# Macaron block on eight cores: where the experts' products stand while they are split in two

## The chip, the cores and the metric

The kernel runs on all 8 cores of one Trainium2 chip. Each core takes one of the eight sequences (512 tokens of width 128) and the same weights; no core talks to another. The time is the device time of the slowest core, in microseconds (us), median of the runs. In the profile TensorE is PE (weight loads PEld), VectorE DVE, ScalarE ACT, GpSimd POOL, and SP issues most DMAs.

## The reference, cut to what matters

```python
def _L0_ffn_ref(x, w_router, w_gating, w_gate, w_up, w_down):   # E, F = 8, 512, width 128
    ...                                              # cw: one weight per token and expert
    g = jnp.einsum('bsh,ehf->ebsf', x, w_gate)
    u = jnp.einsum('bsh,ehf->ebsf', x, w_up)
    h = jax.nn.silu(g) * u
    expert_out = jnp.einsum('ebsf,efh->ebsh', h, w_down)
    return jnp.einsum('ebsh,bse->bsh', expert_out, cw)

x = x + 0.5 * _L0_ffn_ref(_layernorm(x), ...)
x = x + _L0_attn_ref(_layernorm(x), ...)             # 16 heads, causal, with a line bias
x = x + 0.5 * _L0_ffn_ref(_layernorm(x), ...)
```

## The kernel before

Every core runs three stages in turn: a layer of experts (about the first 97 us of the trace), the attention (to about 165 us) and the second layer of experts. A fp32 operand of a matmul is split in a high part, its value rounded to the matmul's fp32r type, and a low part, the rest: full minus high. A product takes three matmuls: high by high, low by high, high by low (`product`, L982 to L985).

A layer takes its eight experts one after the other, and an expert in four chunks of 128 hidden columns. Chunks are counted through both layers as `q = 4 n + f` for turn n (0 to 15) and chunk f (0 to 3): layer 0 has q 0 to 31, layer 1 has q 32 to 63. For each chunk:

- PE, `gate_up(n, f)`: six matmuls of 128x512, three into a bank of `G` and three into a bank of `U`. Three pairs of banks take turns, so chunk q reuses those of q-3.
- ACT, `silu(n, f)`, L521: silu of the G bank into `s_buf` in SBUF.
- DVE, `multiply(n, f)`, L722: U bank times `s_buf` into `h_buf` in SBUF (two buffers).
- ACT, `high_part`, L528, for chunks f = 1, 2, 3; DVE, `high_part`, L730, for f = 0: `h_buf` rounded into `h_hi`.
- POOL, `low_part`, L412: `h_buf` minus `h_hi` into `h_lo`.
- PE, `down(n, f)`: three matmuls into a bank of `O`. It is issued three chunks behind (`LAG = 3`): after `gate_up` of chunk q comes `down` of chunk q-3.

The very last chunk of a layer is done in halves, on DVE alone (`finish_chunk`, L740 to L749).

Each engine works through its own list in the order in which it is written, and waits at semaphores. Beside the chunks stand, at fixed places: the next expert's weights, in three parts (gate, up, down): rounded on ACT (`high_weights`, L544) after the silu of f = 0, 1 and 3, and their low parts on DVE (`low_weights`, L774) after the multiply of the same chunks; `weigh` (L760) of the expert before after the multiply of f = 2, and `add` (L768) after that of f = 3; the router's softmax in the first chunks (`softmaxes`, L700 to L702, `expert_weights`, L706 to L710, then `weight_rows`, L715, after chunk f = 1 of the second expert). These rows go to DRAM and come back spread over all partitions (`spread_weights`: 16 KB out, eight transfers of 256 KB in), and `weigh` waits for them. In layer 0 the same SP queue then loads the attention's weights, and only behind them the fifth expert's (`load_later(4)`). The last expert's chunks of layer 0 carry `projection_weights` (L779, L780) and `output_weights` (L784 to L791) on DVE.

These waits matter most. PE, in `gate_up` and `down`:

```python
if q >= len(G):                                  # three banks of each
    pe.wait_ge(h_done, q - len(G) + 1)           # gate_up(q): multiply(q - 3) is done
...
pe.wait_ge(done, count)                          # down(q): low_part(q) is done
```

The order within a chunk, on ACT and on DVE:

```python
silu(n, f)                                       # ACT
if split_after(n, f) is not None:
    high_weights(n + 1, split_after(n, f))       # waits for the load
if f and not last_chunk(n, f):
    high_part(n, f)                              # waits for multiply(n, f)
```

Of the kernel before, what the change touches and what calls it, by code (L numbers as in the profile page):

```python
# [29 lines left out]
def macaron_block(nc, x, wqkv, bqkv, w1p, w2p, scale, wout, bout, w_router, w_gating, w_gate, w_up, w_down, out):  # L30
# [27 lines left out]
    with ExitStack() as ctx:  # L58
# [76 lines left out]
        h_buf = carve(2 * BANK, a=2)  # L135
# [48 lines left out]
        w_part = sem("w_part")  # L184
        gu_done = sem("gu_done")
# [132 lines left out]
        def _(sp):  # L318
# [24 lines left out]
            def load_later(n):  # L343
                sp.wait_ge(w_part, PARTS * fresh(n - 2))
                load_expert(n)
# [40 lines left out]
        def _(pool):  # L386
# [22 lines left out]
            def low_part(n, f):  # L409
                q = n * FC + f  # L410
                pool.wait_ge(hi_done, q + 1)
                nc.gpsimd.tensor_tensor(h_lo[:, f, :], h_buf[:, f % 2, :], h_hi[:, f, :].bitcast(F32),  # L412
                                        ALU.subtract).then_inc(lo_done, 1)
# [29 lines left out]
            for n in range(NE):  # L443
                for f in range(FC):
                    if not last_chunk(n, f):
                        low_part(n, f)
                    constants(n * FC + f - FC)
# [37 lines left out]
            for n in range(NE, TURNS):  # L485
                for f in range(FC):
                    if not last_chunk(n, f):
                        low_part(n, f)

        @block.scalar  # L490
        def _(act):
# [31 lines left out]
            def high_part(n, f):  # L523
                q = n * FC + f
                act.wait_ge(h_done, q + 1)
                if q >= FC:
                    act.wait_ge(down_done, q - (FC - 1))
                nc.scalar.copy(h_hi[:, f, :], h_buf[:, f % 2, :]).then_inc(hi_done, 1)  # L528

            def experts(layer):  # L530
                for n in range(NE * layer, NE * (layer + 1)):
                    for f in range(FC):
                        silu(n, f)
                        if split_after(n, f) is not None:
                            high_weights(n + 1, split_after(n, f))
                        if f and not last_chunk(n, f):
                            high_part(n, f)
# [99 lines left out]
        def _(dve):  # L637
# [79 lines left out]
            def multiply(n, f):  # L717
                q = n * FC + f
                dve.wait_ge(silu_done, q + 1)
                if q >= 2:  # L720
                    dve.wait_ge(lo_done, q - 1)
                nc.vector.tensor_tensor(h_buf[:, f % 2, :], U[buffer(n, f)], s_buf[:, f % 2, :], ALU.mult).then_inc(h_done, 1)  # L722

            def high_part(n, f):

                q = n * FC + f
                dve.wait_ge(h_done, q + 1)
                if q >= FC:
                    dve.wait_ge(down_done, q - (FC - 1))
                nc.vector.tensor_copy(h_hi[:, f, :], h_buf[:, f % 2, :]).then_inc(hi_done, 1)  # L730

            def finish_chunk(n, f):
# [3 lines left out]
                h, hi, lo = h_buf[:, f % 2, :], h_hi[:, f, :], h_lo[:, f, :]  # L736
                dve.wait_ge(lo_done, q - 1)
                for cols, (silu_in, h_out, _, _, count) in zip(HALVES, counts):
                    dve.wait_ge(silu_in, count)
                    nc.vector.tensor_tensor(h[:, cols], U[buffer(n, f)][:, cols], s_buf[:, f % 2, cols],  # L740
# [53 lines left out]
            def experts(layer):  # L794
                first, final = NE * layer, NE * (layer + 1) - 1
                for n in range(first, final + 1):
                    for f in range(FC):
# [4 lines left out]
                        if f == 0:  # L802
                            high_part(n, f)
# [13 lines left out]
                        if split_after(n, f) is not None:  # L817
                            low_weights(n + 1, split_after(n, f))
                        if n == NE - 1 and f == 0:
# [35 lines left out]
            first_low(2)  # L855
# [125 lines left out]
        def _(pe):  # L981
# [30 lines left out]
            def gate_up(n, f):  # L1012
# [3 lines left out]
                if q >= len(G):  # L1016
                    pe.wait_ge(h_done, q - len(G) + 1)
# [7 lines left out]
            def down(n, f):  # L1025
                q = n * FC + f
                if f == 0:
                    pe.wait_ge(w_part, PARTS * fresh(n))
# [13 lines left out]
            def experts(layer):  # L1042
                first, end = NE * layer, NE * (layer + 1)
                router(layer)
                for n in range(first, end):
                    pe.wait_ge(w_part, PARTS * fresh(n) - 1)
# [228 lines left out]
```

## Time and profile before

| | |
|---|---|
| time, median of 3 runs | 247.73 us (247.54 to 255.82) |
| span of the profiled execution, slowest core (core 7) | 246.3 us |
| spans of the eight cores | 239.7 to 246.3 us |
| PE busy | 221.7 us (90%) |
| DVE busy | 178.6 us (73%) |
| ACT busy | 130.0 us (53%) |
| POOL busy | 117.4 us (48%) |
| layer 0, attention, layer 1 | 0 to 97, 97 to 165, 165 to 246 us |

The span runs from the first to the last instruction of that execution. Its device time of its own isn't given beside the three runs; the median is 1.4 us above the span, and what lies around the span is taken as that. A busy PE isn't a PE at its peak: matmuls overlap, and a matmul of 128x512 that lasts 0.40 us is followed by the next after 0.23 us.

### The profile page before, as it was taken

The numbers are of one execution on the slowest core, as the hardware profiler recorded it, in microseconds if no ns is written. First come the engines' busy times: TensorE is split into PE (matmuls) and PEld (weight loads), VectorE is DVE, ScalarE is ACT, GpSimd is POOL, SyncE is SP. The second block draws the span as 40 slices with busy tenths as digits, with TensorE's granted clock in tenths as the row PEclk, the third lists the DMA queues.
The fourth block names the chain that finished last, engine by engine and source line by source line (L and its number), as shares of the span: only waits on it lengthen the run. The fifth ranks groups of instructions, "written<-read, shape, count | busy, mean of one in ns | idle before, by whom it ended". The sixth has DMA issues, their size and how long they took to land.

```text
span 246.3 us, 3468 instructions; the slowest of 8 cores (239.7 to 246.3 us)
## 1 busy us (share of the span) xinstructions
PE 221.7 (90%) x1114; PEld 154.6 (63%) x1114; DVE 178.6 (73%) x460; ACT 130.0 (53%) x227; POOL 117.4 (48%) x129
## 2 busy tenths in 40 slices
PE   7398999429999979895999999999999999999994
PEld 2176888317888856463666453554678777888872
DVE  3567788048889897798679995266477588899764
ACT  2474755046766541163558677611666477667540
POOL 3106968228988740054003434400167478788750
PEclk9999999957999997999999999999999999999999
DMA  4644178713140260000000000000000762430001
GB/s 119 180 128 128 25 183 226 214 53 96 36 128 0 60 196 1 3 0 0 3 2 2 1 4 1 3 0 0 0 3 4 284 241 75 128 129 0 3 0 43
DMA packets 16386, 16.63 MB, mean 67 GB/s; under 512 B 1904, under 2 KB 10736, under 8 KB 16368
## 3 DMA queue, kind: packets, MB, share of 16 engines
q1 hardware_dynamic: 16096, 16.27, 22.2%
q8 instruction: 9, 0.15, 0.3%
q10 hardware_dynamic: 272, 0.13, 0.2%
q14 instruction: 9, 0.07, 0.1%
HBM read 16.07 MB, written 0.29 MB: 66 GB/s over the span
## 4 chain that ended last, share of the span: by engine, by line
PE 58%; DVE 17%; DMA 8%; issue 5%; SPq 5%; ACT 4%; POOL 1%; DVEq 0%; ACTq 0%
PE psum L983 14%; PE psum L984 13%; PE psum L985 13%; DMA w_raw<-in_L_ffn_w_down 7%; PE psum L1135 5%; PE psum L1176 3%; PE psum L1105 3%; DVE shared L722 3%; PE psum L1065 2%; SPq L360 2%; PE psum L1153 2%; SPq L335 2%; DVE xn L922 1%; ACT shared L521 1%; POOL qt L412 1%
## 5 line engine op out<-in xcount | busy, mean ns | idle before, releaser
L412 POOL TENSOR_TENSOR qt<-shared,qt 128x512 fp32r<-128x512 f32 x62 | 89.4, 1443 | 66.4 <-ACT qt L528 34.1
L983 PE MATMUL psum<-xt_hi,w_hi 128*128 128x512 f32 x128 | 51.7, 404 | 8.0 <-DVE w_lo L774 8.0
L722 DVE TENSOR_TENSOR shared<-psum,shared 128x512 f32<-128x512 f32 x62 | 42.6, 687 | 22.1 <-ACT shared L521 21.5
L984 PE MATMUL psum<-xt_lo,w_hi 128*128 128x512 f32 x128 | 51.3, 401 | 0.0
L985 PE MATMUL psum<-xt_hi,w_lo 128*128 128x512 f32 x128 | 50.9, 398 | 0.0
L528 ACT CAST qt<-shared 128x512 fp32r<-128x512 f32 x46 | 28.6, 622 | 37.7 <-DVE shared L722 37.7
L521 ACT ACTIVATE shared<-psum 128x512 f32<-128x512 f32 x62 | 36.8, 595 | 8.6 <-PE psum L985 7.6
L774 DVE TENSOR_TENSOR w_lo<-w_raw,w_hi 128x512 fp32r<-128x512 f32 x39 | 31.3, 806 | 8.7 <-ACT w_hi L544 8.7
L983 PEld LDWEIGHTS psum<-xt_hi,w_hi 128*128 128x128 f32 x128 | 24.4, 191 | 15.2 <-DVE w_lo L774 8.8
L544 ACT CAST w_hi<-w_raw 128x512 fp32r<-128x512 f32 x39 | 23.9, 613 | 10.9 <-DMA w_raw<-in_L_ffn_w_down 10.9
L1065 PE MATMUL psum<-idle 128*128 128x512 bf16 x112 | 28.4, 402 | 1.2 <-DVE idle L837 1.2
L983 PE MATMUL psum<-qt,w_hi 128*128 128x512 f32 (+1 forms) x66 | 26.7, 404 | 2.9 <-POOL qt L412 2.9
L984 PEld LDWEIGHTS psum<-xt_lo,w_hi 128*128 128x128 f32 x128 | 24.6, 192 | 5.4
L985 PEld LDWEIGHTS psum<-xt_hi,w_lo 128*128 128x128 f32 x128 | 24.5, 191 | 5.5
L471 POOL TENSOR_SCALAR_AFFINE_SELECT shared<-shared 128x256 f32<-128x256 f32 x32 | 12.4, 406 | 30.4 <-ACT shared L606 30.1
L985 PE MATMUL psum<-qt,w_lo 128*128 128x512 f32 (+1 forms) x66 | 26.3, 399 | 0.0
L984 PE MATMUL psum<-qt,w_hi 128*128 128x512 f32 (+1 forms) x66 | 26.2, 397 | 0.0
L606 ACT ACTIVATE shared<-psum 128x1024 f32<-128x1024 f32 (+1 forms) x24 | 20.3, 886 | 5.5 <-PE psum L1153 5.5
L922 DVE CUSTOM_DVE_ANT_0 xn<-psum,causal 128x128 bf16<-128x128 f32 (+3 forms) x48 | 19.2, 439 | 3.6 <-PE psum L1135 3.5
L1065 PEld LDWEIGHTS psum<-idle 128*128 128x128 bf16 x112 | 11.1, 103 | 13.3 <-issue 2.7
L1135 PE MATMUL psum<-kt,qt 64*128 64x256 f32 (+2 forms) x64 | 19.2, 379 | 0.2
L983 PEld LDWEIGHTS psum<-qt,w_hi 128*128 128x128 f32 x66 | 12.8, 194 | 8.2 <-POOL qt L412 3.2
(162 smaller groups left out, 273.7 us busy)
## 6 DMA issues: line engine op xcount, KB each, us to landing
shared<-cw_dram SPq DMA_DIRECT2D x16, 256.0 KB, 6.7
w_raw<-in_L_ffn_w_gate SPq DMA_DIRECT2D x14, 256.0 KB, 2.8
w_raw<-in_L_ffn_w_up SPq DMA_DIRECT2D x14, 256.0 KB, 3.7
w_raw<-in_L_ffn_w_down SPq DMA_DIRECT2D x14, 256.0 KB, 5.0
qt<-mt SPq DMA_DIRECT2D x16, 2.0 KB
out<-x_sb SPq DMA_DIRECT2D x4, 64.0 KB, 1.6
shared<-in_L_attn_Wqkv SPq DMA_DIRECT2D x1, 192.0 KB, 7.1
bias<-in_L_attn_bqkv SPq DMA_DIRECT2D x1, 192.0 KB, 9.6
```

The lines of the kernel that those rows point to most:

```text
L412: nc.gpsimd.tensor_tensor(h_lo[:, f, :], h_buf[:, f % 2, :], h_hi[:, f, :].bitcast(F32), ALU.subtract).then_inc(lo_done, 1)
L521: nc.scalar.activation(s_buf[:, f % 2, :], G[buffer(n, f)], ACT.Silu).then_inc(silu_done, 1)
L528: nc.scalar.copy(h_hi[:, f, :], h_buf[:, f % 2, :]).then_inc(hi_done, 1)
L544: nc.scalar.copy(w_hi[:, s, cols], w_raw[:, s, cols]).then_inc(w_part_hi, 1)
L722: nc.vector.tensor_tensor(h_buf[:, f % 2, :], U[buffer(n, f)], s_buf[:, f % 2, :], ALU.mult).then_inc(h_done, 1)
L774: nc.vector.tensor_tensor(w_lo[:, s, cols], w_raw[:, s, cols], w_hi[:, s, cols].bitcast(F32), ALU.subtract).then_inc(w_part, 1)
L922: return nc.vector.tensor_tensor_reduce(out=unused[:, o:o + w], in0=m[:, o:o + w], in1=causal[:, BANK - w:], scale=1.0, scalar=-3.0e38, op ...
L983: nc.tensor.matmul(o, a_hi, b_hi, start=start, stop=False)
L984: nc.tensor.matmul(o, a_hi, b_lo, start=False, stop=False)
L985: return nc.tensor.matmul(o, a_lo, b_hi, start=False, stop=stop)
L1065: nc.tensor.matmul(psum[:, bank, :], idle[:, 0:P], idle[:], start=True, stop=True)
L1135: last = nc.tensor.matmul(m[:, o:o + wide], qt[head(hh), a, P * t:P * (t + 1)], kt[head(hh), a, 0:wide], start=True, stop=True)
```

## The change

The product stays in its U bank. `multiply` writes in place into PSUM, ACT rounds every chunk's product from there (f = 0 too), and DVE subtracts from there, as POOL can't. `h_buf` is gone. In exchange POOL takes one job from DVE, the low part of each expert's down matrix, and its place in the order is behind everything that POOL did before. PE's `gate_up` waits for the low part of chunk q-3 and no longer for its multiply alone. DVE's order in a chunk is now multiply, softmax or weighing work, low part of the next expert's weights (gate and up only), low part of the chunk.

```diff
-            def low_part(n, f):
-                q = n * FC + f
-                pool.wait_ge(hi_done, q + 1)
-                nc.gpsimd.tensor_tensor(h_lo[:, f, :], h_buf[:, f % 2, :], h_hi[:, f, :].bitcast(F32),
-                                        ALU.subtract).then_inc(lo_done, 1)
+            def low_down(n):                               # POOL
+                cols, slots = slice(2 * F, 3 * F), slot(n)
+                if n == 0:
+                    pool.wait_ge(w0_hi, 1)
+                else:
+                    pool.wait_ge(w_part_hi, PARTS * (fresh(n) - 1))
+                nc.gpsimd.tensor_tensor(w_lo[:, slots, cols], w_raw[:, slots, cols], w_hi[:, slots, cols].bitcast(F32),
+                                        ALU.subtract).then_inc(w_down_lo, 1)
...
-                nc.scalar.copy(h_hi[:, f, :], h_buf[:, f % 2, :]).then_inc(hi_done, 1)
+                nc.scalar.copy(h_hi[:, f, :], U[buffer(n, f)]).then_inc(hi_done, 1)
...
-                        if f and not last_chunk(n, f):     # ACT
+                        if not last_chunk(n, f):
                             high_part(n, f)
...
-                if q >= 2:                                 # DVE
-                    dve.wait_ge(lo_done, q - 1)
-                nc.vector.tensor_tensor(h_buf[:, f % 2, :], U[buffer(n, f)], s_buf[:, f % 2, :], ALU.mult).then_inc(h_done, 1)
-            def high_part(n, f):
...
+                nc.vector.tensor_tensor(U[buffer(n, f)], U[buffer(n, f)], s_buf[:, f % 2, :], ALU.mult).then_inc(h_done, 1)
+            def low_part(n, f):
+                dve.wait_ge(hi_done, n * FC + f + 1)
+                nc.vector.tensor_tensor(h_lo[:, f, :], U[buffer(n, f)], h_hi[:, f, :].bitcast(F32),
+                                        ALU.subtract).then_inc(lo_done, 1)
...
-                        if split_after(n, f) is not None:  # DVE
+                        if split_after(n, f) in (0, 1):
                             low_weights(n + 1, split_after(n, f))
+                        if not last_chunk(n, f):
+                            low_part(n, f)
...
-                    pe.wait_ge(h_done, q - len(G) + 1)
+                    pe.wait_ge(lo_done, q - len(G) + 1)
...
-                    pe.wait_ge(w_part, PARTS * fresh(n))   # down, f == 0
+                    pe.wait_ge(w_down_lo, fresh(n))
```

`finish_chunk` works on the U bank in the same way. DVE's `first_low(2)`, the low part of the first down matrix, goes to POOL; POOL's constants for the attention are spread over its shorter list; SP's `load_later(n)` waits for both counts of expert n-2, `w_part` and `w_down_lo`.

## Rows read from the trace of the kernel before

**Rows 1.** The page, first line.

```profile
span 246.3 us, 3468 instructions; the slowest of 8 cores (239.7 to 246.3 us)
```

**Rows 2.** Groups by shape: line, engine, operation, shapes, count, busy, mean ns, idle before.

```profile
L412 POOL TENSOR_TENSOR qt<-shared,qt 128x512 fp32r<-128x512 f32 x62 | 89.4, 1443 | 66.4 <-ACT qt L528 34.1 <-DVE qt L730 31.8
...
L722 DVE TENSOR_TENSOR shared<-psum,shared 128x512 f32<-128x512 f32 x62 | 42.6, 687 | 22.1 <-ACT shared L521 21.5
...
L774 DVE TENSOR_TENSOR w_lo<-w_raw,w_hi 128x512 fp32r<-128x512 f32 x39 | 31.3, 806 | 8.7 <-ACT w_hi L544 8.7
...
L585 ACT CAST qt<-psum 128x512 fp32r<-128x512 f32 x8 | 4.7, 587 | 5.5 <-PE psum L1105 5.5
```

**Rows 3.** Timeline, PE, around the gap of layer 0: start, duration, idle before.

```profile
54.03 0.79 PE L983 MATMUL psum<-xt_hi,w_hi 128*128 128x512 f32 x1 [8.01 <-DVE w_lo L774]
...
58.47 0.54 PE L984 MATMUL psum<-xt_lo,w_hi 128*128 128x512 f32 x1
```

**Rows 4.** Windows: length, busy of PE, PEld, DVE, ACT, POOL, granted clock, DMA.

```profile
54.00:64.00 10.00, 9.97 (x34) 7.99 (x35) 8.69 (x12) 6.62 (x13) 8.79 (x11) 0.76 0.28 81
```

**Rows 5.** Timeline, SP, ACT and DVE, what leads to the gap's end.

```profile
27.62 0.34 SPq L331 DMA_DIRECT2D cw_dram<-cw_rows  x1
...
51.44 0.62 ACT L544 CAST w_hi<-w_raw 128x512 fp32r<-128x512 f32 x1 [10.07 <-DMA w_raw<-in_L_ffn_w_down]
51.96 0.59 ACT L521 ACTIVATE shared<-psum 128x512 f32<-128x512 f32 x1
...
52.09 0.69 DVE L774 TENSOR_TENSOR w_lo<-w_raw,w_hi 128x512 fp32r<-128x512 f32 x1 [8.73 <-ACT w_hi L544]
52.70 0.68 DVE L722 TENSOR_TENSOR shared<-psum,shared 128x512 f32<-128x512 f32 x1
```

**Rows 6.** Timeline, DVE, layer 1: chunks 32, 34, 37, 40 and 62.

```profile
176.15 0.69 DVE L722 TENSOR_TENSOR shared<-psum,shared 128x512 f32<-128x512 f32 x1 [2.33 <-ACT shared L521]
...
179.75 0.22 DVE L706 TENSOR_TENSOR route<-route 128x32 f32<-128x32 f32 x1
...
180.65 1.28 DVE L710 TENSOR_TENSOR cw<-route,cws 128x32 f32<-128x32 f32 x1
...
185.97 0.27 DVE L715 COPY cw_rows<-psum 32x128 f32<-32x128 f32 x1
186.17 0.99 DVE L774 TENSOR_TENSOR w_lo<-w_raw,w_hi 128x512 fp32r<-128x512 f32 x1
...
193.95 0.69 DVE L760 TENSOR_TENSOR shared<-psum,shared 128x512 f32<-128x512 f32 x1 [1.81 <-DMA shared<-cw_dram]
...
236.46 0.69 DVE L722 TENSOR_TENSOR shared<-psum,shared 128x512 f32<-128x512 f32 x1 [1.40 <-ACT shared L521]
```

**Rows 7.** Timeline, POOL, one low part.

```profile
184.93 1.68 POOL L412 TENSOR_TENSOR qt<-shared,qt 128x512 fp32r<-128x512 f32 x1 [0.39 <-DVE qt L730]
```

**Rows 8.** Timeline, PE, layer 1: first matmuls of `gate_up` 44 and 62.

```profile
196.50 0.50 PE L983 MATMUL psum<-xt_hi,w_hi 128*128 128x512 f32 x1
...
234.24 0.39 PE L983 MATMUL psum<-xt_hi,w_hi 128*128 128x512 f32 x1
```

**Rows 9.** Timeline, DVE, the end of layer 0.

```profile
83.56 0.69 DVE L722 TENSOR_TENSOR shared<-psum,shared 128x512 f32<-128x512 f32 x1 [0.20 <-ACT shared L521]
...
85.17 1.67 DVE L780 TENSOR_TENSOR wa_lo<-shared,wa_hi 128x512 fp32r<-128x512 f32 x1
...
88.33 1.42 DVE L791 TENSOR_TENSOR bias_rows<-bias,bias_hi 1x256 fp32r<-1x256 f32 x1
...
91.51 0.76 DVE L740 TENSOR_TENSOR shared<-psum,shared 128x256 f32<-128x256 f32 x2 [0.44 <-ACT shared L519]
...
92.74 0.75 DVE L749 TENSOR_TENSOR qt<-shared,qt 128x256 fp32r<-128x256 f32 x2
```

**Rows 10.** Timeline, PE, the end of layer 0: `down` 30, and what follows `down` 31.

```profile
92.52 0.51 PE L983 MATMUL psum<-qt,w_hi 128*128 128x512 f32 x1 [1.98 <-POOL qt L412]
...
94.96 1.92 PE L1065 MATMUL psum<-idle 128*128 128x512 bf16 x5
```

More of the change, by code:

```diff
@@ L134, in macaron_block @@
         s_buf = carve(2 * BANK, a=2)
-        h_buf = carve(2 * BANK, a=2)
         o_tmp = carve(BANK)
@@ L184, in macaron_block @@
         w_part = sem("w_part")
+        w_down_lo = sem("w_down_lo")
         gu_done = sem("gu_done")
@@ L343, in load_later @@
             def load_later(n):
-                sp.wait_ge(w_part, PARTS * fresh(n - 2))
+                sp.wait_ge(w_part, 2 * fresh(n - 2))
+                sp.wait_ge(w_down_lo, fresh(n - 2))
                 load_expert(n)
@@ L441, in constants @@
                     assert links == CONSTS
[L443 to L447, printed above, removed]
+            low_down(0)
+            low_down(1)
+            for i in range(10):
+                constants(i)
+            low_down(2)
+            for i in range(10, 3 * NT + 2):
+                constants(i)
+            low_down(3)
+            low_down(4)
+            constants(3 * NT + 2)
+            for n in range(5, NE):
+                low_down(n)
             def low_operands(cat, full, low, high, cols):
@@ L485, in _ @@
             for n in range(NE, TURNS):
-                for f in range(FC):
-                    if not last_chunk(n, f):
-                        low_part(n, f)
+                if n not in RESIDENT:
+                    low_down(n)
         @block.scalar
@@ L719, in multiply @@
                 dve.wait_ge(silu_done, q + 1)
-                if q >= 2:
-                    dve.wait_ge(lo_done, q - 1)
-                nc.vector.tensor_tensor(h_buf[:, f % 2, :], U[buffer(n, f)], s_buf[:, f % 2, :], ALU.mult).then_inc(h_done, 1)
-            def high_part(n, f):
[L726 to L730, printed above, removed]
+                nc.vector.tensor_tensor(U[buffer(n, f)], U[buffer(n, f)], s_buf[:, f % 2, :], ALU.mult).then_inc(h_done, 1)
[3 more added lines that the diff above has]
+                                        ALU.subtract).then_inc(lo_done, 1)
             def finish_chunk(n, f):
@@ L735, in finish_chunk @@
                 counts = ((half_silu, half_h, half_hi, half_lo, layer + 1), (silu_done, h_done, hi_done, lo_done, q + 1))
-                h, hi, lo = h_buf[:, f % 2, :], h_hi[:, f, :], h_lo[:, f, :]
-                dve.wait_ge(lo_done, q - 1)
+                h, hi, lo = U[buffer(n, f)], h_hi[:, f, :], h_lo[:, f, :]
                 for cols, (silu_in, h_out, _, _, count) in zip(HALVES, counts):
                     dve.wait_ge(silu_in, count)
-                    nc.vector.tensor_tensor(h[:, cols], U[buffer(n, f)][:, cols], s_buf[:, f % 2, cols],
+                    nc.vector.tensor_tensor(h[:, cols], h[:, cols], s_buf[:, f % 2, cols],
                                             ALU.mult).then_inc(h_out, 1)
@@ L801, in experts @@
                             multiply(n, f)
-                        if f == 0:
-                            high_part(n, f)
                         at = n - first, f
@@ L854, in _ @@
             first_low(1)
-            first_low(2)
             shift_logits(0)
@@ L1045, in experts @@
                 for n in range(first, end):
-                    pe.wait_ge(w_part, PARTS * fresh(n) - 1)
+                    pe.wait_ge(w_part, 2 * fresh(n))
                     for f in range(FC):
```

## The prediction

> **What bounds the kernel now.** I read the page first, then the busy time by windows, the groups by shape, and the timelines of single engines. The span is 246.3 us [rows 1]; the median of the three runs is 1.4 us above it, and I add that at the end. PE bounds both layers of experts: a chunk is nine matmuls at 0.232 us, 2.09 us, and from `gate_up` 44 to `gate_up` 62 the 18 chunks take 37.7 us, 2.10 each [rows 8]. It stands still in three places. In layer 0 it is idle for 8.0 us, waiting for the fifth expert's weights [rows 3]; what ends that wait began with the router's rows at 27.62, went through the SP queue and ended with the load, at 51.44 [rows 5]. PE then runs cold: from 54.03 to 58.47 ten matmuls, 0.43 us apart, in a stretch with a granted clock of 0.76, so partly at the 1.2 GHz level [rows 3, 4]. At the end of layer 0 it waits 1.98 us for POOL [rows 10]. The rest is DVE's and ACT's slack, and this change spends it.
>
> **DVE's load.** Removed: 16 casts and 14 low parts of down matrices. Added: 62 subtractions of 128x512 with one input in PSUM, as L722 has: 0.69 us each, the next starting after 0.60 [rows 2, 5]. An expert then costs DVE twelve such instructions.
>
> **The new step of a chunk.** After a multiply of 0.69, ACT casts from PSUM, 0.59 by L585 [rows 2], and some 0.07 go into two handovers, so the low part starts 1.35 after the multiply. One other instruction between them (0.60) is hidden. The next multiply starts 0.60 later: a chunk takes DVE 1.95 us, PE 2.09. PE stays the bound, by 0.14 per chunk, but it now needs the low part of chunk q-3 ahead of `gate_up` q, 1.39 us earlier than before. So the slack is small and comes back slowly, and the question is which waits sit ahead of a low part on DVE or ahead of a cast on ACT.
>
> **Start of layer 1.** Multiply 32 starts at 176.15 as before [rows 6]. Then five steps of 1.95 to multiply 37, plus 0.40 because `expert_weights` outlasts the cast. Its five operations take 1.13: 0.90 to the start of L710, and 0.23 for L710, which now lasts 1.28 though L706 of the same size lasts 0.22 [rows 6]; a POOL instruction held it, and POOL is idle there afterwards. So multiply 37 is at 186.3 and the router's rows at 186.9, against 185.97 [rows 6]: 0.93 later. `weigh` of the first expert waited for these rows to come back, until 193.95, at no cost, since POOL had its input already [rows 6]. It now ends at 194.9, and behind it in DVE's order stand low weights (0.60) and then low part 40, done at 196.8. `gate_up` 43, which started a chunk and 0.1 ahead of 196.50 [rows 8], so at 194.3, waits for that: **+2.4 us** at `gate_up` 44. DVE's multiply 41 is then at 196.7, with hardly any slack.
>
> **The shared port, once per expert.** DVE instructions with both inputs in SBUF finish late when POOL is working: L774 at 186.17 lasts 0.99, ending 0.55 after the POOL instruction of 184.93 ends [rows 6, 7]; the mean of L774 is 0.81 against 0.69 alone [rows 2, 5]. With the change POOL starts each down matrix's low part when ACT has rounded it, in chunk f = 3. From a multiply of f = 2, when DVE sets the pace, that rounding ends 2.32 later and POOL starts at about 2.42; DVE's `add`, with two SBUF inputs, comes at 1.95 + 0.60 = 2.55. POOL is first by about 0.1, holds for 1.3 (1.44 in the mean of L412 [rows 2], which contains its own holds), and `add` ends 0.55 later, at 4.27, where the low part would have started at 3.30. That costs 0.87 per expert, so an expert takes DVE 4 x 1.95 + 0.87 = 8.67 us against PE's 8.35: DVE becomes the bound. In layer 1 this happens in five experts (10 to 14). Multiply 62 comes at 196.7 + 21 x 1.95 + 5 x 0.87 = 242.0, against 236.46 [rows 6]: **+5.5 us**, the 2.4 included. When PE sets the pace the two start within 0.1 of each other and either may be first; without any hold the 2.4 would stay. I take the holds, because the weighing wait has just put DVE in the lead. Behind multiply 62 the last chunk's two casts from PSUM cost **+0.1**.
>
> The Trainium skill (SBUF — State Buffer, Who interferes with whom) says that a DVE instruction with at most one SBUF input doesn't meet POOL, and one with two inputs meets a POOL instruction that reads SBUF. By that rule the new subtractions are free of holds and POOL's reads fall from 62 to 14 in the layers; the trace agrees as far as L722's even 687 ns go [rows 2]. A sum by that alone is the third rival.
>
> **The gap of layer 0.** By the same steps multiply 5 and the rows come 0.33 later than now, and with them the load: 51.77. What PE did before the gap changes too. ACT stands in front of the fifth expert's `high_weights`, and its cast of chunk 12 is behind that. Before, DVE did this cast (f = 0) and POOL the rest, so PE could finish `gate_up` 15 and `down` 12. Now these nine matmuls wait until after the load: ACT's cast starts 0.5 behind 51.77 and ends at 52.9; DVE's low weights start at 52.4 (0.65 behind ACT, as 52.09 is behind 51.44), low part 12 ends at 53.7 [rows 5], and PE restarts at 53.8, 0.26 sooner than at 54.03 [rows 3]. The cold stretch is as long, but does the old nine first: 9 x 0.232 - 0.26 = **+1.8 us**. The loads before it stay hidden behind the gap, POOL's later end of a down matrix (1.3 for 0.6) too: without that cover it would cost 0.7 per load.
>
> **The end of layer 0.** Two POOL holds go: L780 lasts 1.67 and L791 1.42 [rows 9], against about 0.69 and 0.3. The chunks with the attention's weights take 2.25 and 2.45 (their work on DVE is 1.05 and 1.25 without the holds, by the timeline between the rows), the next 1.95: the last chunk starts 6.65 after multiply 28, before 7.95; then 1.7 to its first low half (1.6 before, 91.51 to 93.1 [rows 9]) and 1.3 of matmuls. PE ends 9.65 after multiply 28, before 11.4 (83.56 to 94.96 [rows 9, 10]): **-1.75 us**. The holds at `add` in experts 3 to 6 eat part of it: DVE comes to multiply 28 some 0.95 behind PE's pace, the cold stretch having given it slack. Layer 0 in all: +1.8 - 1.75 + 0.95 = **+1.0**.
>
> **Sum.** 1.0 + 5.5 + 0.1 = 6.6 us; 246.3 + 6.6 + 1.4 = **254.3**. The attention isn't touched; POOL's constants are done long before it. At the start POOL's first down matrix meets DVE's first low parts: nothing if DVE is first, up to 1.3 if POOL is.
>
> **The unknown cost** is DVE's write to PSUM, which no row shows. From below: -0.1 (the bubble behind L722, 0.69 for 0.60 net, shrinks); from above +0.1. I take 0, L722 being nearest. 0.1 on the step is 2.1 us in layer 1 and about 0.9 in layer 0. The Trainium skill (Advanced Engine Details and Errata, The Read-Write Bubble) puts DVE closer to SBUF and ACT closer to PSUM; VectorE: DVE Perf Modes (the errata's table) has 62 cycles more for a PSUM source, 0.065 us. An estimate with that on the write too would be +1.9 us. No row bears it out: L722 from PSUM and L774 alone last the same.
>
> **Rivals.**
> 1. *No holds at `add`* (DVE first, or a lead too short to hold it): 0.1 + 2.4 + 0.1 gives 250.3. For it: a lead of 0.1 us only. Against: L710 was held by a POOL instruction with as little lead. 0.27.
> 2. *PSUM writes dear*, with the holds: 254.3 + 3.0 = 257.3. 0.13.
> 3. *Not slower: the freed port decides.* If ACT's cast and the low part stay out of PE's way (the step below about 1.65, so that rows and `weigh` come no later than before), then L710's 1.06 comes off the way to the load and the end of layer 0 gives 1.75: 247.7 - 2.8 = 244.9, or about 247 with the nine matmuls behind the gap. It decides from that step of 1.65 down; the nearest rows make it 1.95. 0.12.
> 4. *The product in place does nothing*: DVE's order is unchanged in effect because ACT lags anyway; 247.7, counted with the third.
>
> **Chances.** Forecast 0.45, for 253 to 256.5; the rivals as given; 0.03 for other things. The limit of 2%, about what a measurement of this kernel tells from no change, is at 242.8 and 252.7. Faster 0.03, same 0.38 (first and most of third), slower 0.59. The range goes from 248.5, below the first rival, to 258, above the second.
>
> **What would show it.** Right: PE restarts near 53.8 with `gate_up` 15; `weigh` at 194.9 and PE idle 2 us behind it; L768 in five experts of layer 1 at 1.5 us and more, DVE over 95% busy there and PE with short waits on the low part; PE's last wait of layer 0 shorter. Wrong: L768 at 0.69 (first rival), L722 over 0.75 (second), low part 40 ahead of `weigh`'s end or the chunk's step under 1.7 (third). The largest risk is the order of POOL and `add`, 3 us on 0.1 us.

## The result, and the profile after

The changed kernel takes 264.07 us (median of 4 runs, 262.57 to 271.78), the kernel before 247.63 us beside it (247.35 to 255.82). The ratio is 1.065, with a 95% interval of 1.056 to 1.075. The prediction had the direction and missed the size: 264 lies outside the range of 248.5 to 258. In some executions the chip granted a lower clock to a die or to both, whatever the kernel; ratios leave them out, and where too few executions are left, the stages of the cores without it (the undisturbed ones below) are read.

The first view is the page of the changed kernel: its first line, its chain and two of its groups by line [rows 1, 2]. In the by-shape view, `add` (L773, before L768) now shows its own mean.

```profile
span 263.8 us, 3408 instructions; the slowest of 8 cores (248.8 to 263.8 us)
...
DVE 40%; PE 32%; DMA 12%; ACT 11%; issue 3%; SPq 1%; POOL 0%; DVEq 0%
...
L735 DVE TENSOR_TENSOR qt<-psum,qt 128x512 fp32r<-128x512 f32 x62 | 42.7, 688 | 10.1 <-ACT qt L538 7.8
L731 DVE TENSOR_TENSOR psum<-psum,shared 128x512 f32<-128x512 f32 x62 | 42.7, 689 | 3.7 <-ACT shared L531 3.5
```

```profile
L773 DVE TENSOR_TENSOR shared<-shared 128x512 f32<-128x512 f32 x12 | 17.4, 1449 | 0.0
```

The write into PSUM costs nothing that can be seen: L731 lasts 689 ns, L722 lasted 687. `add` has a mean of 1449 ns where the free instruction of its size takes 0.68 us.

The second reading is the span of each core cut in three, from the timelines of DVE: start to the first write of the layer's output into `x_sb`, from there to multiply 32, and from there to the end. This cut gives all that follows its place.

| kernel, means of 8 cores (lowest to highest), us | layer 0 | attention | layer 1 |
|---|---|---|---|
| before | 94.3 (90.8 to 97.1) | 79.1 (79.0 to 79.1) | 70.0 (69.9 to 70.2) |
| after | 98.7 (96.1 to 100.5) | 81.0 (79.1 to 88.7) | 74.9 (73.6 to 76.2) |
| before, slowest core | 97.1 | 79.0 | 70.2 |
| after, slowest core | 100.4 | 88.7 | 74.7 |

For the slowest core that is +3.2, +9.7 and +4.6. More than half of the loss lies in the stage that I had called untouched. The timeline of PE there, in the slowest core, and then its windows (length; busy of PE, PEld, DVE, ACT, POOL; granted clock; DMA):

```profile
111.75 3.83 PE L1069 MATMUL psum<-idle 128*128 128x512 bf16 x17
118.13 0.63 PE L1109 MATMUL psum<-ident,qcat 128*128 128x128 f32 x4 [2.55 <-DVE qcat L901]
```

```profile
110.00:120.00 10.00, 7.45 (x37) 3.62 (x36) 8.97 (x20) 4.81 (x10) 6.42 (x5) 0.97 0.00 1
120.00:130.00 10.00, 10.00 (x31) 5.77 (x30) 3.12 (x14) 2.93 (x5) 0.00 (x0) 0.50 0.01 2
130.00:140.00 10.00, 10.00 (x35) 6.71 (x35) 4.54 (x18) 2.93 (x5) 0.00 (x0) 0.50 0.00 0
140.00:150.00 10.00, 9.60 (x55) 6.76 (x54) 8.87 (x47) 7.28 (x11) 3.04 (x8) 0.84 0.00 1
```

The matmuls on `idle` are fillers (`keep_clock(26, 5)`) that keep PE at work while the queries are made. They run out, PE stands for 2.55 us, and about 1.2 us after it restarts the granted clock is 0.50, the 1.2 GHz level, and stays there for some 24 us (by windows of 1 us, 119.3 to 143.2): 31 and 35 matmuls in 10 us, where the same core with longer fillers lets 58 and 60 of the same work through (run 1 below). In another of the four executions core 6 stood out in the same way (260.9 us at a mean clock of 0.93), without a trace to show where. Four other cores (0, 2, 4, 6) of the profiled one fell briefly and lost 1.5 to 1.6 us; cores 1, 3 and 7 didn't fall, with the same 2.54 to 2.56 us of idle. The profiled kernel before has that same idle and no fall in any of its eight cores. Its slowest core, PE and windows:

```profile
114.87 0.63 PE L1105 MATMUL psum<-ident,qcat 128*128 128x128 f32 x4 [2.54 <-DVE qcat L897]
```

```profile
110.00:120.00 10.00, 7.46 (x41) 4.31 (x39) 7.74 (x22) 3.31 (x7) 3.81 (x3) 1.00 0.00 0
120.00:130.00 10.00, 9.89 (x58) 6.48 (x57) 7.35 (x32) 5.40 (x10) 0.00 (x0) 1.00 0.01 3
```

Layer 1 shows DVE's list as forecast. Timeline of DVE from multiply 32, then one expert, with POOL's row:

```profile
189.07 0.70 DVE L731 TENSOR_TENSOR psum<-psum,shared 128x512 f32<-128x512 f32 x1 [2.33 <-ACT shared L531]
190.42 0.69 DVE L735 TENSOR_TENSOR qt<-psum,qt 128x512 fp32r<-128x512 f32 x1 [0.65 <-ACT qt L538]
191.03 0.69 DVE L731 TENSOR_TENSOR psum<-psum,shared 128x512 f32<-128x512 f32 x1
...
194.50 0.22 DVE L720 TENSOR_TENSOR cw<-route,cws 128x32 f32<-128x32 f32 x1
...
199.11 0.69 DVE L731 TENSOR_TENSOR psum<-psum,shared 128x512 f32<-128x512 f32 x1
...
206.58 0.69 DVE L765 TENSOR_TENSOR shared<-psum,shared 128x512 f32<-128x512 f32 x1 [0.90 <-DMA shared<-cw_dram]
207.19 0.68 DVE L779 TENSOR_TENSOR w_lo<-w_raw,w_hi 128x512 fp32r<-128x512 f32 x1
207.79 0.68 DVE L735 TENSOR_TENSOR qt<-psum,qt 128x512 fp32r<-128x512 f32 x1
...
212.29 0.69 DVE L731 TENSOR_TENSOR psum<-psum,shared 128x512 f32<-128x512 f32 x1
212.89 1.69 DVE L773 TENSOR_TENSOR shared<-shared 128x512 f32<-128x512 f32 x1
214.50 0.68 DVE L735 TENSOR_TENSOR qt<-psum,qt 128x512 fp32r<-128x512 f32 x1
```

```profile
212.73 1.29 POOL L416 TENSOR_TENSOR w_lo<-w_raw,w_hi 128x512 fp32r<-128x512 f32 x1 [7.95 <-ACT w_hi L554]
```

A chunk takes DVE 1.96 us (189.07 to 191.03). POOL starts at 212.73, `add` 0.16 us behind it, and `add` ends at 214.58, 0.56 after POOL. The same happens at 221.54, 230.21, 238.86 and 247.51: five holds, `add` taking 1.68 to 1.69, some 8.65 us apart. The Trainium skill (SBUF — State Buffer, Who interferes with whom) has the rule: a DVE instruction with two SBUF inputs and a POOL instruction that reads SBUF exclude each other, and the first to issue wins; the trace agrees, and L731 and L735, with one SBUF input each, are never held (at most 700 and 693 ns in 62 each).

### The profile page after: what moved, and what is told of

Read it like the earlier page. It is cut to its first block, busy times and chain, and to the rows that moved or that the text cites. A ratio compares the mean times of both kernels' runs of the same rounds, so it can differ in the third digit from the quotient of the medians.

```text
span 263.8 us, 3408 instructions; the slowest of 8 cores (248.8 to 263.8 us)
## 1 busy us (share of the span) xinstructions
PE 237.9 (90%) x1114; PEld 161.9 (61%) x1114; DVE 197.2 (75%) x492; ACT 136.6 (52%) x243; POOL 47.4 (18%) x81
## 4 chain that ended last, share of the span: by engine, by line
DVE 40%; PE 32%; DMA 12%; ACT 11%; issue 3%; SPq 1%; POOL 0%; DVEq 0%
DVE qt L735 10%; DVE psum L731 10%; ACT qt L538 7%; DMA w_raw<-in_L_ffn_w_down 6%; PE psum L1139 6%; PE psum L1109 5%; DMA shared<-cw_dram 4%; DVE shared L773 4%; PE psum L987 4%; PE psum L989 3%; PE psum L988 3%; PE psum L1180 3%; PE psum L1069 3%; PE psum L1157 2%; ACT shared L616 1%
## 5 line engine op out<-in xcount | busy, mean ns | idle before, releaser
L987 PE MATMUL psum<-xt_hi,w_hi 128*128 128x512 f32 x128 | 53.2, 416 | 9.5 <-DVE qt L735 9.3
L538 ACT CAST qt<-psum 128x512 fp32r<-128x512 f32 x62 | 36.4, 587 | 47.3 <-DVE psum L731 47.3
L735 DVE TENSOR_TENSOR qt<-psum,qt 128x512 fp32r<-128x512 f32 x62 | 42.7, 688 | 10.1 <-ACT qt L538 7.8
L731 DVE TENSOR_TENSOR psum<-psum,shared 128x512 f32<-128x512 f32 x62 | 42.7, 689 | 3.7 <-ACT shared L531 3.5
L416 POOL TENSOR_TENSOR w_lo<-w_raw,w_hi 128x512 fp32r<-128x512 f32 x14 | 19.1, 1363 | 124.2 <-ACT w_hi L554 124.2
L531 ACT ACTIVATE shared<-psum 128x512 f32<-128x512 f32 x62 | 37.5, 604 | 1.8 <-PE psum L989 0.8
L1069 PE MATMUL psum<-idle 128*128 128x512 bf16 x112 | 31.6, 434 | 1.2 <-DVE idle L842 1.2
L926 DVE CUSTOM_DVE_ANT_0 xn<-psum,causal 128x128 bf16<-128x128 f32 (+3 forms) x48 | 19.4, 441 | 10.7 <-PE psum L1139 10.7
L1139 PE MATMUL psum<-kt,qt 64*128 64x256 f32 (+2 forms) x64 | 22.5, 455 | 0.1
L779 DVE TENSOR_TENSOR w_lo<-w_raw,w_hi 128x512 fp32r<-128x512 f32 x26 | 17.6, 678 | 5.6 <-ACT w_hi L554 5.6
L1069 PEld LDWEIGHTS psum<-idle 128*128 128x128 bf16 x112 | 11.8, 109 | 15.0 <-issue 5.5
```

What stands on the lines that cost most here:

```text
L531: nc.scalar.activation(s_buf[:, f % 2, :], G[buffer(n, f)], ACT.Silu).then_inc(silu_done, 1)
L538: nc.scalar.copy(h_hi[:, f, :], U[buffer(n, f)]).then_inc(hi_done, 1)
L731: nc.vector.tensor_tensor(U[buffer(n, f)], U[buffer(n, f)], s_buf[:, f % 2, :], ALU.mult).then_inc(h_done, 1)
L735: nc.vector.tensor_tensor(h_lo[:, f, :], U[buffer(n, f)], h_hi[:, f, :].bitcast(F32), ALU.subtract).then_inc(lo_done, 1)
L926: return nc.vector.tensor_tensor_reduce(out=unused[:, o:o + w], in0=m[:, o:o + w], in1=causal[:, BANK - w:], scale=1.0, scalar=-3.0e38, op ...
L987: nc.tensor.matmul(o, a_hi, b_hi, start=start, stop=False)
```

## The experiments

Three questions were asked. Why did the attention lose time (theory A: the idle behind the fillers costs the clock; rival: something else of the change slows the attention)? What does DVE's list cost in layer 1: the holds, the wait of the first `weigh`, or the held bank? And what is layer 0's share, at the gap and at its end?

**1. Longer fillers on the changed kernel** (`after_fill`).

```diff
-            keep_clock(26, 5)
+            keep_clock(37, 5)
```

> The changed kernel, with 37 instead of 26 filler matmuls on TensorE at the start of the attention, which cover the 2.55 us in which TensorE stood still before the clock fell in five of eight cores. Theory A (idle engine ahead of the attention loses the clock): no core below 1.00 between the fillers and the end of the attention, the stage again 79.1 us in every core instead of 79.1 to 88.7, and the time 254 to 256 us. Theory B (the clock falls for what the whole kernel does, or by chance): some core still loses it, and the time stays at 261 to 265 us.

256.52 us (255.94 to 257.81), ratio 1.033 (1.029 to 1.036): 7.5 us less than the changed kernel. The attention takes 79.0 to 79.1 in all eight cores. In core 5, the slowest again, timeline of PE and windows:

```profile
109.79 7.72 PE L1069 MATMUL psum<-idle 128*128 128x512 bf16 x35
117.68 0.63 PE L1109 MATMUL psum<-ident,qcat 128*128 128x128 f32 x4 [0.18 <-issue]
```

```profile
120.00:130.00 10.00, 10.00 (x58) 6.68 (x57) 6.43 (x29) 5.68 (x10) 0.00 (x0) 1.00 0.01 2
130.00:140.00 10.00, 9.77 (x60) 6.02 (x59) 9.93 (x49) 7.52 (x12) 3.10 (x8) 1.00 0.01 1
```

Theory A holds: with the idle filled the clock stays at 2.4 GHz, and the attention is back at the 79.1 us of the kernel before, so that nothing else of the change had slowed it.

**2. The same on the kernel before** (`before_fill`, the same edit).

> The kernel before with the same 37 fillers. Its eight profiled cores never lost the clock at this place. Theory A: 247 to 248 us, no change; theory B: the same.

247.41 us, ratio 0.997 (0.993 to 1.001). The fillers gain nothing where the clock doesn't fall, so in the executions that the ratio compares the 7.5 us is a price of the change. The kernel before may not be immune: in four of its 19 executions on this chip (250.89 to 254.73 us) one or two cores alone took 3 to 7 us longer than the other six or seven, at a mean clock of 0.93 to 0.95, and in none of the 12 with longer fillers. No trace of these was kept, so whether their loss is this one isn't shown.

**3. `add` ahead of POOL** (`after_fill_add_first`: run 1, and POOL's low part waits until the `add` has been done).

```diff
+                    if n % NE >= 3:
+                        pool.wait_ge(o_added, added(n - 2))
```

> As after_fill, and GpSimd starts the low part of a down matrix only behind VectorE's add of the same chunk. My theory (the shared port is held once per expert): add lasts 0.69 instead of 1.69 in all experts, layer 1 is 3 us shorter than in after_fill (the step per expert goes from 8.67 to TensorE's 8.35) and layer 0 up to 1 us: 3 to 4 us in all, some 251 us. Rival (VectorE's twelve instructions alone are the bound): under 1 us.

252.17 us, ratio 1.015 (1.008 to 1.022), 4.4 us less than run 1. Layer 1 falls from 75.2 to 72.3 in the mean, layer 0 from 97.5 to 95.8. DVE and POOL in the slowest core:

```profile
202.33 0.68 DVE L775 TENSOR_TENSOR shared<-shared 128x512 f32<-128x512 f32 x1
```

```profile
203.16 1.30 POOL L418 TENSOR_TENSOR w_lo<-w_raw,w_hi 128x512 fp32r<-128x512 f32 x1 [10.56 <-DVE shared L775]
```

`add` is down to 0.68, and nobody waits for POOL's later end. The order of two instructions at most 0.16 us apart, in five experts of each layer, was worth 4.4 us.

**4. The kernel before, with seven copies on DVE at the end of layer 0** (`before_late`). PE idles longer there and reaches the attention later. Does that alone bring the clock down?

```diff
+                if layer == 0:
+                    for _ in range(7):
+                        link(nc.vector.tensor_copy(xn[:], x_sb[:].rearrange('p t d -> p (t d)')))
```

> The kernel before with seven dependent copies of 128x512 on VectorE ahead of the last weighing of layer 0, 3.3 us in which TensorE waits, so the attention is reached 3.3 us later and after a longer idle stretch. If the longer idle stretch at the end of layer 0 is what brings the attention's clock down (theory C), cores lose it in the attention here too and the time grows by far more than 3.3 us, to 255 and more; if it takes something else of the change, 251 us and the stage at 79.1 us in all cores.

250.45 us, ratio 1.005 (0.999 to 1.011), far less than the 255 of theory C; but the clock does fall, behind an idle of 2.54 to 2.55 us, in six of eight cores, whose attention takes 80.6 to 81.9. Cores 3 and 7 (79.1 and 79.5) keep 1.00 there. Windows of core 5, the end of layer 0 and then the idle behind the fillers:

```profile
92.00:94.00 2.00, 2.00 (x7) 0.93 (x7) 1.83 (x6) 0.00 (x0) 0.00 (x0) 0.50 0.00 0
...
112.00:114.00 2.00, 0.00 (x0) 0.00 (x0) 1.93 (x3) 1.37 (x3) 1.40 (x2) 1.00 0.00 0
114.00:116.00 2.00, 1.79 (x9) 1.48 (x10) 0.96 (x4) 0.59 (x1) 1.24 (x1) 0.65 0.00 0
116.00:118.00 2.00, 2.00 (x6) 0.80 (x4) 0.51 (x1) 0.00 (x0) 0.00 (x0) 0.50 0.00 0
```

So a kernel without any of the change can lose the clock at the same place when work ahead of the attention is shifted. The edit also leaves PE idle or cold at the end of layer 0, and so does the change, so two readings remained: C1, that the idle and cold stretch there prepares the fall, and C2, that the time of arrival does. C2 already fits badly: the six idles that fell ended at 112.64 to 114.21, and that of core 7 of the kernel before ended later, at 114.87, without a fall.

**5. C1 against C2** (`before_late_warm`, and again as `before_late_warm_2` and `before_late_warm_3`): run 4 with the idle at the end of layer 0 filled.

```diff
-                keep_clock(5)
+                keep_clock(20 if layer == 0 else 5)
```

> before_late with 15 more filler matmuls of TensorE under the delayed end of layer 0. before_late lost the clock at the start of the attention in six of eight cores (79.5 to 81.9 us for the stage). Theory C1, the idle and cold stretch at the end of layer 0 prepares it: here no core loses it, 79.1 us in all. Theory C2, only the later time of arrival matters: again several cores lose it.

> As before_late_warm. C1 (the idle and cold stretch at the end of layer 0 prepares the later loss): no core loses the clock in the attention, 79.1 us in all. C2 (only the later arrival matters): several cores lose it, 79.5 to 82 us.

> As before_late_warm. C1 (the idle and cold stretch at the end of layer 0 prepares the later loss): 79.1 us for the attention in all undisturbed cores. C2 (only the later arrival matters): 79.5 to 82 us in several.

All three were disturbed (262.35 and 267.34; 265.06 and 261.10; median 265.01 us of four). Only two cores of the first were clean, with 79.2 and 80.5 us of attention. In the third, three cores took 79.0 to 79.1 and five 80.7 to 81.4, and core 1 of these five had shown a clock of 1.00 from 88 to 100 us, through the end of layer 0. That speaks against C1 alone, and so do cores 3 and 7 of run 4, which were at 0.50 in part of the stretch from 92 to 96 us and didn't fall later. Against C2 alone speaks, besides the above, core 3 of the changed kernel: its idle ended at 117.75, later than that of cores 0 and 2 (116.50 and 116.66), which fell, and it didn't. Why one core falls and another doesn't stays open; what is shown is that no core falls once the idle is gone.

**6. Low part ahead of the first `weigh`** (`early_low_part`: run 3, and in the third expert of each layer, f = 0, the low part goes first).

```diff
                         if at == (2, 0):
+                            low_part(n, f)
                             weigh(first)
...
-                        if not last_chunk(n, f):
+                        if not last_chunk(n, f) and at != (2, 0):
```

> after_fill_add_first, and in chunk f = 0 of each layer's third expert the low part stands ahead of weigh, which waits for the router's rows. My theory (TensorE waits because low part 40 is behind weigh): low part 40 is done 2 us sooner, TensorE's wait of 1.7 to 2.3 us at gate_up 43 goes, and layer 1 is 1 to 2 us shorter (70 to 73 us by core, against 71.0 to 74.2). Rival (VectorE is what is late, whatever its order): layer 1 as in after_fill_add_first.

254.54 us, ratio 1.018 (1.009 to 1.027), no gain on run 3. Layer 1 takes 72.5 in the mean (71.2 to 73.6) against 72.3. What came in place of the wait stands in the slowest core, ACT and then PE:

```profile
206.96 0.62 ACT L556 CAST w_hi<-w_raw 128x512 fp32r<-128x512 f32 x1 [2.84 <-DMA w_raw<-in_L_ffn_w_down]
207.48 0.58 ACT L540 CAST qt<-psum 128x512 fp32r<-128x512 f32 x1
```

```profile
208.95 0.50 PE L990 MATMUL psum<-xt_hi,w_hi 128*128 128x512 f32 x1 [1.87 <-DVE qt L737]
```

ACT waits for the load of turn 12 with the cast of chunk 44 queued behind it, and PE behind that. Cores without this wait have 71.2. The low part no longer waits for the rows, but a wait on a load takes the place of that wait.

**7. The cast ahead of the weights at the gap** (`gap_in_order`: run 3, and in turn 3, f = 0, ACT rounds the chunk ahead of `high_weights`, and DVE does its low part ahead of `low_weights`).

```diff
+                        if (n, f) == (3, 0):
+                            high_part(n, f)                # ACT, ahead of the weights
...
+                        if (n, f) == (3, 0):
+                            low_part(n, f)                 # DVE, likewise
```

> after_fill_add_first, and in chunk 12 of layer 0 alone the cast stands ahead of ScalarE's wait for the fifth expert's weights, and the low part ahead of VectorE's. My theory (nine matmuls are put off until behind the load): TensorE does gate_up 15 and down 12 ahead of the gap again, restarts with gate_up 16, and layer 0 is about 2 us shorter in the cores where it ends last: 250 us. Rival (the gap's end and the cold clock take it back): no change.

257.21 us (253.62 to 261.74), ratio 1.017 (1.005 to 1.029), level with run 3. Layer 0 takes 97.4 in the mean, against 95.8 of run 3 and 97.1 of run 6, but the load's arrival alone differs by 5 us between the cores. Counted from the moment at which ACT takes up the late weights to multiply 28, it is 32.9 in the mean, against 33.0 and 33.6: at most 0.7 gained for nine matmuls (2.09) moved ahead of the gap. PE restarts 3.44 behind ACT's start, where the changed kernel restarted after 2.00, since `gate_up` 16 now waits for low part 13, which stands behind both low weights in DVE's list.

**8. All in order** (`all_in_order`: runs 3, 6 and 7, and at the end of layer 0 the low parts behind the attention's weights).

```diff
                         if n == NE - 1 and f == 0:
                             projection_weights()
                         if n == NE - 1 and f == 1:
                             output_weights()
+                        if not last_chunk(n, f) and at != (2, 0) and (n, f) != (3, 0):
+                            low_part(n, f)
```

> All of these together (fillers, GpSimd behind add, low part 40 ahead of weigh, chunk 12 ahead of the fifth expert's weights), and the attention's weights on VectorE ahead of low parts 28 and 29, where they cover ScalarE's cast (0.65 us each, twice). By my terms 252.2 - 1.5 - 2 - 1.3 = 247.4 us: the kernel before, with what is left of layer 1 (1 to 2 us) against what layer 0 gains at its end. Rival (the step of 1.95 us alone is too long): 249 us and more.

255.57 us in the median, three of the six executions being disturbed. Ratio 1.004 (0.995 to 1.014), the undisturbed runs at 250.21 to 251.59 us beside 248.54 to 250.97 of the kernel before. Layer 0 takes 95.0 in the mean, layer 1 72.0, with 71.3 in three cores. The intervals of the times overlap with run 3's, but the rows show what the order at the end of layer 0 gained. DVE in core 0, from multiply 28:

```profile
84.25 0.70 DVE L735 TENSOR_TENSOR psum<-psum,shared 128x512 f32<-128x512 f32 x1
...
85.92 0.68 DVE L739 TENSOR_TENSOR qt<-psum,qt 128x512 fp32r<-128x512 f32 x1
86.52 0.69 DVE L735 TENSOR_TENSOR psum<-psum,shared 128x512 f32<-128x512 f32 x1
...
91.09 0.76 DVE L749 TENSOR_TENSOR psum<-psum,shared 128x256 f32<-128x256 f32 x2
```

Multiplies 28 to 29 now take 2.27 in every core, 29 to 30 take 2.62, and PE ends 9.4 to 9.7 after multiply 28, where run 7 has 11.0 to 12.0 in its eight cores: 1.8 us less in the mean.

**9. The product in SBUF again** (`product_in_sbuf`: run 1 with `h_buf` as in the kernel before, and PE's `gate_up` waiting for the multiply alone; DVE's list stays).

```diff
-                nc.vector.tensor_tensor(U[buffer(n, f)], U[buffer(n, f)], s_buf[:, f % 2, :], ALU.mult).then_inc(h_done, 1)
+                nc.vector.tensor_tensor(h_buf[:, f % 2, :], U[buffer(n, f)], s_buf[:, f % 2, :], ALU.mult).then_inc(h_done, 1)
...
-                    pe.wait_ge(lo_done, q - len(G) + 1)
+                    pe.wait_ge(h_done, q - len(G) + 1)
```

> after_fill with the product in SBUF as before: VectorE multiplies into its two buffers, ScalarE casts and VectorE subtracts from there, and TensorE's gate_up waits for the multiply of chunk q-3 again; the split of the work over the engines stays as changed. If the held bank is what costs (theory D), the time falls by several us, towards 250. If VectorE's list is what costs (mine), VectorE stays over 95% busy in layer 1 and the time stays within 2 us of after_fill's 256.5, as 1.4 us of slack per layer is all that the bank gives; with two SBUF inputs the low part can now be held by GpSimd too.

258.90 us, ratio 1.038 (1.029 to 1.047), layer 1 at 75.7 against 75.2 of run 1. Giving the bank back sooner gained nothing. The run has a small cost of its own: ACT's cast lasts 621 ns from SBUF and 587 from PSUM, a chunk takes DVE 1.98 in place of 1.95, and in the quickest cores 64.45 us pass from multiply 32 to 62, against 63.55. So DVE's list sets the pace in both, and the held bank isn't the cost.

**10. The same order in turn 11 too** (`casts_before_loads`: run 8 with `(n, f) in ((3, 0), (11, 0))`, repeated as `casts_before_loads_2` and `casts_before_loads_3`).

> all_in_order, and chunk 44 of layer 1 is treated as chunk 12 of layer 0: its cast stands ahead of ScalarE's wait for the next expert's load. If what is left of layer 1 (71.3 to 72.8 us by core, 69.9 before) is this wait, the cores with a wait of ScalarE for the load come down to those without, 71.3, and the time by up to 1 us. If it is only the late start (low part 32 and the first chunks' step), nothing changes.

> As casts_before_loads: if the cast behind the load is what is left of layer 1 beyond 71.3 us, cores with a wait of ScalarE for that load come down to 71.3; if not, they stay at up to 72.8.

> As casts_before_loads: layer 1 at 71.3 us in every undisturbed core, if the cast behind the load is what is left beyond that; up to 72.8 if not.

Mostly disturbed: 262.74, 263.19 and 255.92 us. The first gave a ratio of 1.010 (0.998 to 1.022) against a kernel before as disturbed as itself. Clean were two cores of the second: layer 1 at 71.3 in both, as in the best three of run 8. No gain beyond run 8 is shown.

**11. The gap of layer 0 itself.** SP loads the attention's weights ahead of the fifth expert's. Here the expert's load goes first, in the kernel before (`before_load_first`, and `before_load_first_2`) and on top of run 10 (`after_load_first`, and `after_load_first_2`), all with the longer fillers.

```diff
             spread_weights(0)
+            load_later(4)
             sp.wait_ge(const, 1)
...
-            for n in (*range(4, NE), NE + 2, NE + 3):
+            for n in (*range(5, NE), NE + 2, NE + 3):
```

> The kernel before (with 37 fillers, which change nothing there), and the fifth expert's weights are loaded ahead of the attention's. The gap of 8.0 us ends with that load, issued at 39.2 behind 5.4 us of issues; now it is issued at 33.7 and has the DMA engines to itself: the gap shrinks by 5 us or more, the cold stretch with it: 240 to 243 us. If the DMA engines' load is what delays it and not the place in the queue, 245 us and more.

> As before_load_first: 241 to 243 us, 5 us under the kernel before.

> casts_before_loads with the same change of the loads. The gap goes as in before_load_first, but VectorE's late start and its step of 1.95 us are no longer hidden behind it: 243 to 246 us, 1 to 4 us above before_load_first. Were my terms of layer 0 wrong (the new split costs nothing outside the gap), it would be level with it.

> As after_load_first. My terms: 1 to 2 us above before_load_first by layer 1 (71.3 against 69.9 us), less what the end of layer 0 gives; level with it if the gain at the end of layer 0 (GpSimd's holds gone, no wait for its low part) is as large.

| | time, us | layer 0 | layer 1 |
|---|---|---|---|
| before_load_first | 242.90 (241.88 to 253.69) | 89.5 | 70.3 |
| before_load_first_2, stages of six clean cores | 253.16 (251.81 to 253.86), all disturbed | 89.2 to 91.1 | 69.9 to 70.6 |
| after_load_first | 242.57 (241.26 to 246.51) | 88.7 | 71.6 |
| after_load_first_2 | 243.27 (241.68 to 253.00) | 88.4 | 72.1 |

These are the fastest of the study, about 5 us under the 247.6 of the kernel before. (The measured ratios, 0.930 with 0.919 to 0.940 and 0.929 with 0.921 to 0.938, stand against a disturbed kernel before and flatter them.) Timeline of PE and windows of the slowest core of `before_load_first`:

```profile
46.10 0.50 PE L984 MATMUL psum<-xt_hi,w_hi 128*128 128x512 f32 x1 [0.56 <-DVE w_lo L775]
...
55.61 0.50 PE L984 MATMUL psum<-xt_hi,w_hi 128*128 128x512 f32 x1 [0.72 <-DVE w_lo L775]
```

```profile
50.00:60.00 10.00, 9.28 (x39) 6.58 (x38) 8.15 (x11) 5.98 (x12) 7.77 (x10) 1.00 0.30 97
```

The 8.01 us of idle and the cold matmuls behind it [rows 3, 4] are gone. Between the two designs no difference is shown: the changed one is about 1 us shorter in layer 0 and 1 to 2 us longer in layer 1. In cores 4 and 7 of `after_load_first` the load still came late (PE idle for 4.98 and 3.31 us), so that version depends more on its arrival.

## Why the prediction was wrong, step by step

**"The attention isn't touched": wrong, and the largest miss**, +9.7 us in the slowest core where I had 0. No instruction of it changed, but I had priced it as a fixed stretch and not asked what would become of PE's 2.5 us of idle behind fixed fillers when what comes ahead of it shifts. Run 1 returns 7.5 us; run 4 brings the fall about without the change. Without it 256.5 lies inside my range and 2.2 above the forecast, but partly by luck: in the slowest core of `after` layer 0 was 2.2 us dearer than I had it and layer 1 was 1.0 cheaper.

**The end of layer 0: the gain of 1.75 didn't come.** I had -1.75. Here are DVE's rows in the changed kernel, as [rows 9], then PE's, as [rows 10].

```profile
85.98 0.68 DVE L731 TENSOR_TENSOR psum<-psum,shared 128x512 f32<-128x512 f32 x1
87.31 0.69 DVE L735 TENSOR_TENSOR qt<-psum,qt 128x512 fp32r<-128x512 f32 x1 [0.65 <-ACT qt L538]
...
88.37 0.69 DVE L785 TENSOR_TENSOR wa_lo<-shared,wa_hi 128x512 fp32r<-128x512 f32 x1
88.98 0.69 DVE L731 TENSOR_TENSOR psum<-psum,shared 128x512 f32<-128x512 f32 x1
...
91.91 0.41 DVE L796 TENSOR_TENSOR bias_rows<-bias,bias_hi 1x256 fp32r<-1x256 f32 x1
92.35 0.70 DVE L731 TENSOR_TENSOR psum<-psum,shared 128x512 f32<-128x512 f32 x1
...
94.31 0.75 DVE L745 TENSOR_TENSOR psum<-psum,shared 128x256 f32<-128x256 f32 x2
```

```profile
94.45 0.50 PE L987 MATMUL psum<-qt,w_hi 128*128 128x512 f32 x1 [2.42 <-DVE qt L735]
...
97.55 1.93 PE L1069 MATMUL psum<-idle 128*128 128x512 bf16 x4
```

The two holds did go (L785 0.69, was 1.67; L796 0.41, was 1.42). But I had let the attention's weights fill the time in which ACT rounds the product. In the code they stand behind the low part, so DVE first waits 0.65 us for ACT and does them afterwards: multiplies 28 to 29 take 3.00 and 29 to 30 take 3.37, where I had 2.25 and 2.45. The last chunk begins 8.33 after multiply 28 (6.65 predicted, 7.95 before), and PE ends 11.57 after it (9.65 predicted, 11.4 before). The -1.75 became +0.2, which accounts for most of the 2.2 us between my +1.0 for layer 0 and the measured +3.2. Run 8 confirms this step as the one that failed: with the order that I had in mind, the three times are 2.27, 2.62 and 9.4 to 9.7. Another 0.65 us lies behind PE's end (2.83 to the first write of `x_sb`, before 2.18), where I had nothing; PE is at a granted clock of 0.50 there until 102 us at least, in the kernel before until 96 to 97.

**The gap of layer 0: right in its sum.** PE, then ACT:

```profile
47.80 0.40 PE L989 MATMUL psum<-qt,w_lo 128*128 128x512 f32 x1
53.30 0.79 PE L987 MATMUL psum<-xt_hi,w_hi 128*128 128x512 f32 x1 [5.11 <-DVE qt L735]
```

```profile
51.31 0.62 ACT L554 CAST w_hi<-w_raw 128x512 fp32r<-128x512 f32 x1 [6.68 <-DMA w_raw<-in_L_ffn_w_down]
51.83 0.58 ACT L538 CAST qt<-psum 128x512 fp32r<-128x512 f32 x1
```

PE restarts at 53.30 with `gate_up` 15 (53.8 forecast), released by the low part behind ACT's cast at 51.83. The sum of the two terms, +1.8 for the nine matmuls and +0.95 for the holds, can be read apart from the load's arrival: from ACT's start on the late weights to multiply 28 the slowest core takes 34.67 us (51.31 to 85.98). My terms gave 34.5 (83.56 + 1.8 + 0.95 against 51.77), the kernel before has 32.12 (51.44 to 83.56); in the mean of eight cores it is 34.7 against 31.9. How it splits is less sure: without the holds it is 33.0 (run 3) and 33.6 (run 6), which leaves 1.1 to 1.7 for each of the two.

**Layer 1: right in mechanism, 1 us too high.** Predicted +5.6, measured +4.6. The step is 1.96 (1.95); multiply 32 to 37 takes 10.04 (10.15); L720 lasts 0.22 without its hold, as said; `add` is held in five experts, and an expert takes 8.65 (8.67). From multiply 32 to 62 it is 64.55 us (65.85), before 60.31. The mis-sized term is the first `weigh`'s. Low part 40 ended 19.4 after multiply 32 and not 20.65, as `weigh` started 17.51 after it and not 18.73. The rows left DVE when forecast (10.64, I had 10.75), but `weigh` started 6.87 behind them, where I had taken over the 7.98 of one core of the kernel before. That size was luck: in the eight cores of the changed kernel it is 5.88 to 8.46. Behind multiply 62 the end took 0.34 longer, where I had 0.1. Run 3 prices the holds in this layer at 2.9 us; some 2.3 us over the kernel before (72.3 against 70.0) remain. Run 6 shows that order at the first `weigh` doesn't remove these; in its slowest core the load of turn 12 is the next wait in line. The 71.2 to 71.3 of cores without that wait still lie 1.3 above the kernel before, and no run takes that apart.

**The holds in layer 0: right.** `add` lasted 1.68 to 1.79 in four of its experts; in the fifth (66.66 us) it was first by 0.01, took 0.68, and POOL took 1.82 instead.

**The rivals.** *No holds at `add`* fell: POOL was first by 0.05 to 0.16 us in nine of ten experts, about the lead of 0.1 that I had worked out; run 3 is the rival's world, and gives 252.2 where I had 250.3. *PSUM writes dear* fell: 689 ns against 687. The Trainium skill (Advanced Engine Details and Errata, The Read-Write Bubble) puts DVE closer to SBUF; for an instruction that already reads PSUM, these runs show no price on writing there too. *The freed port decides* fell: the step is 1.96 and not 1.65, though the holds that it named did vanish. No rival had a clock that falls in a stage which the change doesn't edit: it was left to the 0.03 for other things, unnamed. And 0.38 for no change was too much.

## What to carry to other kernels

When an edit shifts work in time, list the later places where PE stands idle between fixed fillers, and price the loss of its clock there, even if no instruction of that stage changes. Before moving a job to GpSimd, look which two-SBUF-input instruction of VectorE comes up at the moment it starts; let that instruction go first, if GpSimd's result can wait. And the largest gain lay beside the change: the order of loads in one queue was worth about 5 us, as much as the change had cost layer 1.

## What the runs showed of the hardware

- **The same idle, different clocks.** 2.54 to 2.56 us of idle on PE were followed by the 1.2 GHz level in 5 of 8 cores of the changed kernel, in 6 of 8 of run 4 and in none of the profiled kernel before. Neither a cold stretch earlier nor the time of arrival alone sorts them.
- **The fall isn't always short.** Most cores were back after a loss of 1.5 to 1.6 us; one stayed at 0.50 for some 24 us and lost 9.6 us, though its PE was busy for 10.00 of 10 us in both windows from 120 to 140 and no matmul there waited for another engine.
- **A hold outlasts its cause.** `add` began 0.16 us behind POOL's instruction and ended 0.56 us after it: 1.69 us in place of 0.68.
